# Four layers in one launch: x of half 1 loaded by itself, a first root on ScalarE, and new orders on four engines

**Profiler page.** How to read it: one execution, slowest core, us unless ns; L and a number is a source line. 1 busy time by engine, 2 the same in 40 slices (tenths; PEclk the granted TensorE clock), 3 DMA queues, 4 the chain that set the end, 5 groups by cost and what they waited for, 6 DMA issues and landing times.

```text
span 84.5 us, 1644 instructions; the slowest of 8 cores (82.7 to 84.5 us)
## 1 busy us (share of the span) xinstructions
PE 78.2 (93%) x576; PEld 73.1 (86%) x576; DVE 58.2 (69%) x197; ACT 42.1 (50%) x119; POOL 11.9 (14%) x26
## 2 busy tenths in 40 slices
PE   5979999998999999998999999999999999999910
PEld 5969978996989999896999995999998999999800
DVE  0055086497889998997999893796998525569160
ACT  4284599702968875998980304524131532326110
POOL 6630200072020000031000601200030200002000
PEclk9999999999999999999999999999999999999999
DMA  0989999999999940000000000000000000000101
GB/s 4 238 185 231 306 321 289 338 331 322 326 326 330 322 198 8 8 0 0 0 0 0 8 0 0 4 0 0 0 8 0 0 0 0 0 0 0 62 0 62
DMA packets 2329, 8.92 MB, mean 106 GB/s; under 512 B 393, under 2 KB 658, under 8 KB 1810
## 3 DMA queue, kind: packets, MB, share of 16 engines
q1 hardware_dynamic: 2178, 8.44, 32.5%
q10 hardware_dynamic: 144, 0.39, 1.3%
HBM read 8.57 MB, written 0.26 MB: 105 GB/s over the span
## 4 chain that ended last, share of the span: by engine, by line
PE 67%; DVE 17%; issue 6%; DMA 5%; POOL 1%; ACT 0%; DVEq 0%
PE bank L522 17%; PE bank L534 8%; PE bank L269 6%; PE bank L476 6%; PE bank L320 6%; PE bank L435 5%; DMA gate_a_and_x<-in_head_a 5%; DVE w_sums L1215 3%; DVE mixture L1085 2%; PE bank L291 2%; PE bank L509 2%; PE bank L276 2%; PE bank L496 2%; PE bank L354 2%; PE bank L484 1%
## 5 line engine op out<-in xcount | busy, mean ns | idle before, releaser
L522 PE MATMUL bank<-x_turned,weights_sb 128*128 128x128 f32 x128 | 15.7, 276 | 0.0
L522 PEld LDWEIGHTS bank<-x_turned,weights_sb 128*128 128x128 f32 x128 | 15.2, 192 | 0.4 <-ACT x_turned L717 0.3
L810 ACT ACTIVATE expert_hidden<-bank,vectors_sb 128x128 f32<-128x128 f32 x42 | 13.0, 374 | 2.5 <-PE bank L407 1.8
L407 PE MATMUL bank<-gelu_h,weights_sb 128*128 128x128 f32 x84 | 12.7, 277 | 0.2 <-ACT expert_hidden L810 0.2
L435 PE MATMUL bank<-weights_sb,expert_hidden 128*128 128x128 f32 x80 | 12.3, 277 | 0.0
L407 PEld LDWEIGHTS bank<-gelu_h,weights_sb 128*128 128x128 f32 x84 | 11.1, 191 | 0.7 <-issue 0.4
L435 PEld LDWEIGHTS bank<-weights_sb,expert_hidden 128*128 128x128 f32 x80 | 10.6, 192 | 0.1
L1371 POOL TENSOR_TENSOR ln_rstd<-ln_rstd,neg_half 128x1 f32<-128x1 f32 x7 | 4.3, 620 | 43.7 <-DVE ln_rstd L1013 36.9
L838 ACT ACTIVATE expert_hidden<-bank 128x128 f32<-128x128 f32 x16 | 4.4, 277 | 10.4 <-PE bank L522 10.4
L534 PE MATMUL bank<-weights_sb,expert_hidden 128*128 128x256 f32 x32 | 8.2, 380 | 0.0
L1140 DVE SCALAR_TENSOR_TENSOR expert_hidden<-expert_hidden,bank 128x128 f32<-128x128 f32 x16 | 4.5, 280 | 4.0 <-ACT expert_hidden L838 4.0
(11 more groups left out here) (169 smaller groups left out, 123.6 us busy)
## 6 DMA issues: line engine op xcount, KB each, us to landing
weights_sb<-in_weights SPq DMA_DIRECT2D x4, 1024.0 KB, 21.3
weights_sb<-in_weights SPq DMA_DIRECT2D x2, 768.0 KB, 12.2
weights_sb<-in_weights SPq DMA_DIRECT2D x2, 512.0 KB, 10.3
gate_a_and_x<-in_head_a ACTq DMA_DIRECT2D x1, 384.0 KB, 4.4
gate_x_and_x<-in_head_x SPq DMA_DIRECT2D x1, 384.0 KB, 6.3
weights_sb<-in_weights SPq DMA_DIRECT2D x1, 384.0 KB, 14.6
consts_sb<-in_consts SPq DMA_DIRECT2D x1, 264.0 KB, 6.5
weights_sb<-in_weights SPq DMA_DIRECT2D x1, 264.0 KB, 7.0
```

The source lines that it names most:

```text
L407: pe.matmul(first_bank[n][:, 0:P], w[:, col:col + P], h_gelu[h][:], start=True, stop=True).then_inc(hid_z[h].sem, 1)
L522: last = pe.matmul(in_ring(h, j)[:, g * P:(g + 1) * P], w[:, col:col + P], x3_t[h][:, kt, :], start=kt == 0, stop=kt == CT - 1)
L810: act.activation(hid[h][:, t, :], first_bank[h * NT + t][:, 0:P], ACT.Gelu, bias=b).then_inc(hid_ready[h].sem, 1)
```

**Starting point.**

| what | value |
|---|---|
| time, median of 3 runs | 85.73 us (85.68 to 85.76) |
| the profiled execution: its own time | 86.29 us |
| its span on the slowest core (7) | 84.5 us |
| spans of all cores | 82.7 to 84.5 us |
| granted TensorE clock, core 7 | 1.000 |
| PE busy | 78.2 us (93%), 576 instructions |
| DVE busy | 58.2 us (69%) |
| ACT busy | 42.1 us (50%) |
| POOL busy | 11.9 us (14%) |
| HBM read | 8.57 MB, done at some 31 us |
| transfer of gate kernel x with x of half 1 | 384 KB, 6.3 us from issue to landing |
| chain that ended last | PE 67%, DVE 17%, issue 6%, DMA 5% |

**Reference program.**

```python
# sub-layer 1: gated recurrence over the tokens
r = sigmoid(x @ Wa.T + ba);  i = sigmoid(x @ Wx.T + bx)
a = exp(-8 * softplus(-Lam) * r);  u = sqrt(1 - a**2) * (i * x)
h[t] = a[t] * h[t-1] + u[t]
x1 = LN(x + h)
# sub-layer 2: eight experts (128 to 512 wide, 20 tiles of 128), top 2 of a softmax, a shared expert, a dense "core"
h = x1 @ down_w;  logits = x1 @ router_w - cost
out = sum_k gate_k * sum_e (gelu(gelu(h * mask) @ w1_e + b1_e) @ w2_e + b2_e)
out = (out + 0.1 * shared(h)) @ up_w + gelu(x1) @ core_w
x2 = LN(x1 + out)
# sub-layer 3: linear attention with a decay, 16 heads
q, k, v = split(x2 @ w_qkv);  q, k = elu(q) + 1, elu(k) + 1
s = decayed_scan(k * v);  z = decayed_scan(k)
x3 = LN(x2 + (q * s / sum(q * z)) @ w_out)
# sub-layer 4: gated feed-forward 256 -> 1024 -> 256, second kernel under a Walsh-Hadamard transform
y = LN(x3 + fwht(silu(x3 @ W1.T) * (x3 @ W3.T)) @ W2.T)
```

**Patch.**

- x of half 1 (128 KB) is a transfer by itself, and the gate kernel of x (256 KB) the first columns of the weights, loaded next. The dense weights (down, router, shared) are loaded behind the second kernels of the experts.
- `keep_warm` is called with 10 and 1 in place of 8, 2 and 3. The four gate products of both kernels stand together.
- The idle products are issued in smaller groups; the last group stands behind the turning of x1.
- The first rstd of LN1 is a square root on ScalarE (its bias is epsilon) and a reciprocal on VectorE, in place of an addition on VectorE and a power on GpSimd.
- The orders of TensorE, ScalarE, VectorE and GpSimd are changed, and more of them than is shown: those of TensorE behind `turn_y1`, of ScalarE behind `hidden(0, 1)`, and of VectorE behind `attend(0)` are left out here. There, too, calls only change places, within a few calls of where they stood, save for the first Hadamard piece, which goes from ahead of `qkv(0, 1)` to behind `attention_out(0)`, and the second one behind the x3 turn of half 0.

```diff
+WX = _cols(CT * D)
...
-            sp.dma_start(heads[1][:], head_x).then_inc(gate_x_loaded.sem, 16)
+            sp.dma_start(x_1[:], x_second).then_inc(x_1_loaded.sem, 16)
+            load(WX, DOWN, gate_x_loaded)
             sp.dma_start(cst[:], consts).then_inc(cst_loaded.sem, 16)
             sp.dma_start(bias_part[0:E + 1, :], b2_rows).then_inc(b2_loaded.sem, 16)
-            load(DOWN, W2, dense_loaded)
             load(W2_END, EW2_MID, ew2a_loaded)
             load(EW2_MID, EW2_END, ew2b_loaded)
+            load(DOWN, W2, dense_loaded)
...
             def gate_products(h, g):
-                if g == 0 and h == 0:
+                if h == 0:
                     pe.wait_ge(gate_a_loaded.sem, 16)
                 else:
+                    pe.wait_ge(x_1_loaded.sem, 16)
+                if g:
                     pe.wait_ge(gate_x_loaded.sem, 16)
                 signal = (r_z, i_z)[g]
                 for c in range(CT):
                     for kt in range(CT):
                         col = (c * CT + kt) * P
-                        last = pe.matmul(gate_out(h, g, c), heads[g][:, col:col + P], x[h][:, kt, :], start=kt == 0, stop=kt == CT - 1)
+                        kernel_tile = w[:, WX + col:WX + col + P] if g else head[:, col:col + P]
+                        last = pe.matmul(gate_out(h, g, c), kernel_tile, x[h][:, kt, :], start=kt == 0, stop=kt == CT - 1)
                     last.then_inc(signal[h].sem, 1)
...
-            keep_warm(8)
+            keep_warm(10)
             gate_products(0, 0)
-            keep_warm(2)
+            keep_warm(1)
             gate_products(1, 0)
             gate_products(0, 1)
+            gate_products(1, 1)
             turn_x0(0)
-            gate_products(1, 1)
             output_biases()
-            keep_warm(3)
             idle(0, 4)
             idle(4, 8)
+            turn_x0(1)
             turn_state0(0)
-            turn_x0(1)
             turn_state0(1)
-            idle(8, 12)
-            idle(12, 16)
-            idle(16, NB1)
+            idle(8, 11)
+            idle(11, 14)
+            idle(14, 17)
             turn_x1_half(0)
             turn_x1_half(1)
+            idle(17, NB1)
             down(0)
             logits(0)
             first(0, 0)
-            turn_y1()
             first(0, 1)
             first(0, 2)
             second(0, 0)
             first(0, 3)
+            first(0, 4)
             second(0, 1)
-            first(0, 4)
+            turn_y1()
...
             def sqrt_table():
                 act.wait_ge(eps_ready.sem, eps_ready.nth())
                 load_table(2, ACT.Sqrt, eps)
+
+            def first_root_of_ln():
+
+                act.wait_ge(ln_mv[0][0].sem, ln_mv[0][0].nth())
+                act.activation(rs[0][:, 0, 0:1], mv[0][:, 0, 1:2], ACT.Sqrt, bias=eps[:, :]).then_inc(first_root.sem, 1)
 
             def last_sqrt_table():
...
@@ -844,61 +855,60 @@
             gate(0, 0, 0)
             gate(0, 0, 1)
             decay_tanh(0)
-            decay_exp(0)
             gate(1, 0, 0)
             gate(1, 0, 1)
+            decay_exp(0)
+            decay_tanh(1)
             gate(0, 1, 0)
-            decay_tanh(1)
             gate(0, 1, 1)
             decay_exp(1)
             sqrt_table()
             root(0)
+            bias_copy()
             root(1)
-            bias_copy()
+            first_root_of_ln()
             gelu_table()
             gate(1, 1, 0)
             gate(1, 1, 1)
             h_act(0)
             idle_copy()
             hidden(0, 0)
-            route_exp(0)
             hidden(0, 1)
...
@@ -1156,8 +1168,11 @@
 
             def first_mean():
                 dve.wait_ge(first_stats.sem, first_stats.nth(CT - 1))
-                then(dve.bn_aggr(mv[0][:, 0, :], st_first[:]), ln_mv[0][0])
-                dve.tensor_scalar(rs[0][:, 0, 0:1], mv[0][:, 0, 1:2], EPS, None, ALU.add).then_inc(ln_var[0][0].sem, 1)
+                dve.bn_aggr(mv[0][:, 0, :], st_first[:]).then_inc(ln_mv[0][0].sem, 1)
+
+            def first_inverse():
+                dve.wait_ge(first_root.sem, first_root.nth())
+                dve.reciprocal(rs[0][:, 0, 1:2], rs[0][:, 0, 0:1]).then_inc(ln_rstd[0][0].sem, 1)
 
             def first_apply(c):
...
@@ -1253,27 +1268,29 @@
             first_step(0)
             first_step(1)
             second_step()
+            attention_decays()
             square(0)
+            gated_x(0)
             gate_w(0)
             square(1)
-            gate_w(1)
-            gated_x(0)
             step_input(0)
             scan(0, 0)
             scan(0, 1)
+            gate_w(1)
             first_stats_of(0)
             first_stats_of(1)
             first_mean()
+            first_inverse()
+            first_apply(0)
+            first_apply(1)
+            first_copy(0)
+            first_copy(1)
             gated_x(1)
             step_input(1)
-            first_apply(0)
-            first_apply(1)
             scan(1, 0)
-            first_copy(0)
-            first_copy(1)
+            routing(0, 0)
             scan(1, 1)
             state1()
-            routing(0, 0)
             routing(0, 1)
             routing(0, 2)
...
@@ -1284,40 +1301,38 @@
             ln1_end(1)
             combine(0, 1)
             butterflies(0, 0)
+            combine(0, 2)
             butterflies(0, 1)
-            combine(0, 2)
-            butterflies(1, 0)
             combine(0, 3)
             combine(0, 4)
-            butterflies(1, 1)
+            butterflies(1, 0)
             combine(0, 5)
             combine(0, 6)
             routing(1, 0)
             combine(0, 7)
             combine(0, 8)
-            butterflies(2, 0)
             routing(1, 1)
+            butterflies(1, 1)
             routing(1, 2)
             ln2_sum(0)
             ln2(0)
-            split_low(0)
-            attention_decays()
+            routing(1, 3)
             ln2_end(0)
-            routing(1, 3)
+            routing(1, 4)
             copy(x2_t[0], x2_turn[0], x2_copied[0])
-            routing(1, 4)
-            butterflies(2, 1)
+            butterflies(2, 0)
             routing(1, 5)
+            combine(1, 0)
             keys(0)
+            key_sums(0)
             cut(0, q_low, q_exp, q_min)
-            key_sums(0)
-            combine(1, 0)
+            combine(1, 1)
             queries(0)
-            combine(1, 1)
             values(0)
             combine(1, 2)
             inverses(0)
             combine(1, 3)
+            split_low(0)
             combine(1, 4)
             attend(0)
...
@@ -1412,10 +1428,9 @@
                 pool.tensor_scalar(sw2_tenth[:], w[:, SW2:SW2 + L], 0.1, None, ALU.mult).then_inc(sw2_ready.sem, 1)
 
             clear()
+            clear_gates()
             lambda_exp()
             shared_tenth()
-            rstd(0, 0)
-            clear_gates()
             x1_plus_bias(0)
             rstd(0, 1)
             rstd(1, 0)
```

More of the change, by code:

```diff
@@ L84, with program @@
 CCOLS = C_REV + E
-def program(nc, head_a, head_x, weights, vectors, b2_rows, consts, out):
+def program(nc, head_a, x_second, weights, vectors, b2_rows, consts, out):
     f32 = mybir.dt.float32
@@ L105, in program @@
         ones = sb("ones", [P, P])
-        heads = [sb("gate_a_and_x0", [P, HCOLS]), sb("gate_x_and_x1", [P, HCOLS])]
-        x = [t[:, H_X:HCOLS].rearrange("p (c t) -> p c t", t=P) for t in heads]
+        head, x_1 = sb("gate_a_and_x0", [P, HCOLS]), sb("x1_channels", [P, CT, P])
+        x = [head[:, H_X:HCOLS].rearrange("p (c t) -> p c t", t=P), x_1[:]]
         half_b = sb("half_gate_bias", [P, 2 * CT])
@@ L172, in program @@
         PER = {"scanned": CT, "route": ROUTE, "hid_z": NT, "hid_ready": NT, "out_z": OUTS, "combined": OUTS, "kv_scanned": 2 * CT}
-        PER |= {n: 0 for n in ("ln0_stats", "y_ready", "y_turned", "x1_ready", "x1_turn", "x1_copied")}
+        PER |= {n: 0 for n in ("ln0_var", "ln0_stats", "y_ready", "y_turned", "x1_ready", "x1_turn", "x1_copied")}
         PER |= {n: CT for n in ("r_z", "i_z", "r_tanh", "i_tanh", "s_ready")}
@@ L180, in S2 @@
             return [Signal(name, 1, sem, h * PER.get(name, 1)) for h in range(HALVES)]
-        vec_loaded, cst_loaded, gate_a_loaded, gate_x_loaded = (
-            S(n, 16) for n in ("vec_loaded", "cst_loaded", "gate_a_loaded", "gate_x_loaded"))
+        vec_loaded, cst_loaded, gate_a_loaded, gate_x_loaded, x_1_loaded = (
+            S(n, 16) for n in ("vec_loaded", "cst_loaded", "gate_a_loaded", "gate_x_loaded", "x_1_loaded"))
+        first_root = S("first_root")
         gate_bias, lam_ready, lam_exp = S("gate_bias"), S("lam_ready"), S("lam_exp")
@@ L564, in _ @@
             first(0, 3)
+            first(0, 4)
             second(0, 1)
-            first(0, 4)
+            turn_y1()
             first(0, 5)
+            first(0, 6)
             second(0, 2)
+            first(0, 7)
+            second(0, 4)
+            first(0, 8)
             second(0, 3)
```

(125 more changed lines are left out.)

**Outcome.** The kernel now needs 1.4% less time.

| | before | after |
|---|---|---|
| time, median | 85.75 us (4 runs, 85.68 to 85.76, and one of 96.56) | 84.32 us (4 runs, 84.06 to 84.45) |
| ratio, with its 95% interval | 1 | 0.9858 (0.9817 to 0.9898) |
| span of the slowest core in the profiled execution | 84.5 us | 82.5 us |
| spans of all cores | 82.7 to 84.5 us | 81.7 to 82.5 us |
| median span of the eight cores | 83.1 us | 82.0 us |

The kernel became 1.4 us faster (1.4%).

What follows compares the result with a forecast made beforehand. TensorE was taken to bound 5.2 to 80 us. Down product about 1.5 us forward (dummies 1.1, waits 0.4 to 0.8, start 0.4 against or 0.5 for), 0.2 saved later, 0.3 off: 1.4 us, so 84.3 us; range 83.3 to 85.6.

Steps and rivals of the forecast that it cites:

- TensorE sets the time from 5.2 us on, and what is saved at the front is kept if VectorE moves with it: From 5.2 to 80 us TensorE has hardly a hole; front savings last if VectorE, full from 25 to 30 us, moves too.
- Dummies taken out give back 1.1 us: At the front, one dummy product (0.2 us) before the second gate set and three (0.93 us) before the idle products go.
- The chain of the first LN1 saves some 0.4 us by the root on ScalarE, and more by half 1 behind it: Before the down product: root and reciprocal replace GpSimd's 0.68 us power, saving some 0.4; half 1's gating frees 0.85 of VectorE.
- The first gate product comes up to 0.4 us late, or the fast pace sooner: At the start, two added dummies delay it up to 0.4 us, unless the closed hole brings fast pace, giving 0.5 to 1.
- The later orders save 0.2 and cost 0.3: Butterflies and splits spread thinner on VectorE may save 0.2 us around 35 us; new waits in later orders cost 0.3.
- a front chain rated at 0.4 to 0.8 us: Ahead of the down product: waits and holes give 0.4 to 0.8 us of the about 1.5 us it comes forward.

**Why the prediction was right in its sum, and wrong in several of its terms.**

The forecast was 84.3 us, the measurement 84.32. The main cause of the gain is the data chain of half 0 at the front (scan of the state, its turn on TensorE, statistics, apply, second turn, copies): between its first root and its down product the kernel takes 5.03 us where it took 6.37. The idle products that stand ahead of the turn of its state are done 0.95 us sooner, the apply follows the statistics sooner, and nothing of half 1 stands ahead of the copies. This reaches the end because the later orders were changed with it. The runs tried the dummies, the later orders, the root on ScalarE and the place of x of half 1 each by itself; the new order of the weights' loads and the new orders of the front were not tried apart.

- *TensorE sets the time from 5.2 us on, and what is saved at the front is kept if VectorE moves with it.* The first half failed at the front, where TensorE waits for transfers and for the data chain, as the next points show; the second half held. From the x2 turn of half 0 to TensorE's end all kernels took 41.7 to 41.8 us. The condition was real: with the changed front and the later orders of before, the kernel took 85.22 us, since 1.2 of the 1.3 us went again between the down product and the x2 turn.
- *Dummies taken out give back 1.1 us.* This step failed. With the dummies alone changed the kernel took 85.86 us and its down product came at 18.05 instead of 18.11 us. TensorE was busy with dummies there, but the idle products behind them could not have run much sooner: on all eight cores they now waited for the experts' weights, for 0.36 to 1.17 us, and began only 0.27 us earlier. The term also left out that the change loads these weights ahead of the dense ones. Behind that order the dummies may well be worth something, as in the changed kernel the idle products begin 0.93 us earlier than before; how much is due to the loads and how much to the dummies was not measured.
- *The chain of the first LN1 saves some 0.4 us by the root on ScalarE, and more by half 1 behind it.* The chain was the right place and was rated too low. Between the medians of the eight cores it gave 0.66 us up to the start of the statistics, 0.15 in the statistics, 0.42 from their end to the apply and 0.26 from the apply to the copies, and it lost 0.15 from the copies to the down product, ahead of which six idle matmuls now stand. The 0.66 was not forecast for this chain at all: TensorE runs its products in order, and sixteen idle matmuls stand ahead of the state's turn, in both kernels. On core 3 the first scan was done at 13.08 us in both, and the turn came at 13.83 before and comes at 13.28 now. The two cores of the changed kernel whose idle products still waited longest for weights (0.93 and 0.41 us) show the same from the other side: there the turn came 1.65 and 1.80 us behind the root, on five of the others 1.37. The Trainium skill, "TensorE: Matmul & The Clock Gate", section "Step-by-step: what each phase is for", says that matmuls stay in program order and only weight loads are pulled ahead; the trace agrees, as the turn waited though its operands were there. The root on ScalarE was forecast at 0.4 us: it shortens the chain by up to 0.3 us, and with the power on GpSimd again the kernel took 84.31 us, so nothing of it reaches the time.
- *The first gate product comes up to 0.4 us late, or the fast pace sooner.* Both happened. It starts at 5.33 instead of 4.67 us on the middle core, 0.66 late, and the second set at 6.71 instead of 6.90. The slow pace that this step starts from, 2.07 and 1.75 us for the first two sets, was that of the one late core; on the other seven they took 1.10 to 1.57 and 1.16 us. With x of half 1 behind the gate kernel the kernel took 84.70 us, so its early landing gives some 0.4 us; with the late start it cancels, and the first root stands where it stood (11.77 and 11.74 us). With eight dummies instead of ten the median was 83.98 us, but two of seven executions had a core 1.75 us or more behind.
- *The later orders save 0.2 and cost 0.3.* Mis-sized, because they were taken as a term by themselves. On the old front they bring nothing (85.97 us, and the core span of before). Under the new front they are worth 0.9 us (85.22 against 84.32). The new front brings TensorE forward but not VectorE: with the old later orders TensorE then waits for the gates of half 0 and behind two butterflies, in steps of 0.60 and 0.41 us where one usually takes 0.11, on all eight cores. The new orders have neither wait.

So the forecast of the time was met in part by luck: the dummies' 1.1 us, taken as free time, are nothing by themselves, and a front chain rated at 0.4 to 0.8 us gave 1.3. What stays open is how the new order of loads, the missing dummies and the new front orders share that 1.3 us, and which engine's later order carries the 0.9 us; neither was taken apart.

**What to carry to other kernels.**

Before counting a filler product as time to be won, ask what would run in its place: if the next real product waits for data or for a transfer, taking the filler out gives nothing until that wait is shortened too. On an in-order engine look for real filler work that stands ahead of a product of the critical chain, and see that it can be done before the chain's operands are ready: here that hung on when its weights landed. A change at the front that favours one half leaves the other engines where they were, so test the later orders together with it: here the later orders alone were worth nothing, and the front alone lost most of the gain.

**What the runs showed of the hardware.**

- A late start of TensorE's first real products can make one core late, and with it the time. With eight dummies, a core that waited 1.64 us for its first transfer ran its first two sets of eight gate matmuls in 2.08 and 1.58 us and ended 2.2 us behind all others. On core 7 of the kernel before the wait was 0.51 us, the sets took 2.07 and 1.75 us, and it ended 1.1 us behind all others. All other cores of these two executions took 1.05 to 1.16 us for the second set. A wait alone does not do it: core 0 of the kernel before waited 0.69 us and took 1.16 us for either set. Why the slow pace lasts on some cores stays open.
- How often a core is over 0.9 us behind the middle one: the kernel before in 18 of its 34 executions at full clock, the kernels with the new front and ten dummies in none of 22, with the new front and eight dummies in 2 of 7. Ten dummies on the old front did not prevent it (5 of 10), and the old front with the new later orders had 3 of 12.
- The profile's granted clock does not show this slow pace: from 4 to 10 us it was 1.00 both on the late core with eight dummies and on core 7 of the kernel before, while their matmuls followed one another after 0.21 us and not 0.11. It did show the other case, 0.50 behind a wait of 1.17 us for weights.
- A change of ScalarE's table costs 1.3 us here from the load to the next function (10.36 to 11.65 us on core 3). The Trainium skill, "ScalarE: Activation LUTs", section "What ACT_TABLE_LOAD costs", gives 1283 ns for the load, and the trace agrees (1283 ns); it adds 1380 ns of drain for each switch, and on this kernel the rows show none of it: the load begins 0.02 us behind the activation ahead of it. The measurement decides.
